# A grouped 1x1 convolution with GELU: six of the first twelve loads on a second DMA queue

## The chip, the cores and the metric

One Trainium2 chip, all 8 cores. Each core works on its own data, with no exchange. The metric is the device time in microseconds of the slowest core.

## The reference

```python
xr = jnp.transpose(x, (0, 2, 3, 1)).reshape(B, H, W, 4, 128)
out = jnp.einsum('bhwij,ijk->bhwik', xr, wc)
out = out.reshape(B, H, W, C).transpose(0, 3, 1, 2)
return jax.nn.gelu(x + out, approximate=False)
```

x is 8 x 512 x 128 x 128 and wc is 4 x 128 x 128, both float32. The 512 channels are four groups of 128; each pixel's group is multiplied by the group's 128 x 128 matrix, added to x, and put through GELU.

## The kernel before

A core has one group of channels of four images: 65,536 columns of 128 channels, in 16 tiles of 128 x 4096 (2 MB). SBUF has 12 slots of a tile each, and everything is done in place: TensorE multiplies a tile in chunks of 1024 columns into PSUM, VectorE adds the product to the tile, ScalarE applies GELU, and the slot is stored. SP issues the loads of tiles 0 to 11 and behind them, on the same queue, all stores. ACT's queue has the weights first and, after tile 11's GELU and once the store of tile 6 is done, the loads of tiles 12 to 15, each when its slot has been stored. SP holds back the stores from tile 8 on until tile 14 has landed.

Of the kernel before, what the change touches and what calls it, by code (L numbers as in the profile page):

```python
# [1 line left out]

# [3 lines left out]


BATCH, CHANNELS, HEIGHT, WIDTH = 8, 512, 128, 128
GROUPS = 4
C = CHANNELS // GROUPS  # L10
PIXELS = HEIGHT * WIDTH
CORES = 8
HALVES = CORES // GROUPS
IMAGES = BATCH // HALVES
COLUMNS = IMAGES * PIXELS


WIDE = 4096
TILES = COLUMNS // WIDE
SLOTS = 12  # L20

EMPTIED = 8

BANK = 512
CHUNK = 2 * BANK
CHUNKS = WIDE // CHUNK
PSUM_SLOTS = 4  # L30
DMA = 16


def build_program():
    nc = bass.Bass("TRN2", target_bir_lowering=False)  # L35
    fp32 = mybir.dt.float32
    GELU = mybir.ActivationFunctionType.Gelu
    ADD = mybir.AluOpType.add

    x = nc.dram_tensor("x", [TILES, C, WIDE], fp32, kind="ExternalInput").ap()  # L40
    wc = nc.dram_tensor("wc", [C, C], fp32, kind="ExternalInput").ap()
    out = nc.dram_tensor("out", [TILES, C, WIDE], fp32, kind="ExternalOutput").ap()

    with ExitStack() as ctx:
        weights = ctx.enter_context(nc.sbuf_tensor("weights", [C, C], fp32))
        slots = ctx.enter_context(nc.sbuf_tensor("slots", [C, SLOTS, WIDE], fp32))
        products = ctx.enter_context(nc.psum_tensor("products", [C, PSUM_SLOTS, CHUNK], fp32))

        def sem(name):
            return ctx.enter_context(nc.semaphore(name))  # L50

        weights_loaded = sem("weights_loaded")
        tile_loaded = [sem(f"tile_loaded_{t}") for t in range(TILES)]
        tile_stored = [sem(f"tile_stored_{t}") for t in range(TILES)]
        product_ready = sem("product_ready")
        sum_ready = sem("sum_ready")
        gelu_ready = sem("gelu_ready")

        def cells(t, first, width):
            return slots[:, t % SLOTS, first:first + width]  # L60

        block = ctx.enter_context(nc.Block())

        @block.sync
        def _(sp):
            def load(t):
                sp.dma_start(slots[:, t % SLOTS, :], x[t]).then_inc(tile_loaded[t], DMA)

            def store(t):
                sp.wait_ge(gelu_ready, (t + 1) * CHUNKS)  # L70
                sp.dma_start(out[t], slots[:, t % SLOTS, :]).then_inc(tile_stored[t], DMA)

            for t in range(SLOTS):
                load(t)
            for t in range(EMPTIED):
                store(t)
            sp.wait_ge(tile_loaded[TILES - 2], DMA)
            for t in range(EMPTIED, TILES):
                store(t)
            for t in range(TILES):  # L80
                sp.wait_ge(tile_stored[t], DMA)

        @block.tensor
        def _(pe):
            pe.wait_ge(weights_loaded, DMA)
            for t in range(TILES):
                pe.wait_ge(tile_loaded[t], DMA)
                for k in range(CHUNKS):
                    n = t * CHUNKS + k
                    if n >= PSUM_SLOTS:  # L90
                        pe.wait_ge(sum_ready, n - PSUM_SLOTS + 1)
                    for bank in range(0, CHUNK, BANK):
                        last = nc.tensor.matmul(products[:, n % PSUM_SLOTS, bank:bank + BANK],  # L93
                                                weights[:, :],
                                                cells(t, k * CHUNK + bank, BANK),
                                                start=True, stop=True)
                    last.then_inc(product_ready, 1)

        @block.vector
        def _(dve):  # L100
            for t in range(TILES):
                for k in range(CHUNKS):
                    n = t * CHUNKS + k
                    dve.wait_ge(product_ready, n + 1)  # L104
                    nc.vector.tensor_tensor(cells(t, k * CHUNK, CHUNK), products[:, n % PSUM_SLOTS, :],  # L105
                                            cells(t, k * CHUNK, CHUNK), ADD).then_inc(sum_ready, 1)

        @block.scalar
        def _(act):
            act.dma_start(weights[:, :], wc).then_inc(weights_loaded, DMA)  # L110
            for t in range(TILES):
                if t == SLOTS:
                    act.wait_ge(tile_stored[EMPTIED - 2], DMA)  # L113
                    for u in range(SLOTS, TILES):
                        act.wait_ge(tile_stored[u - SLOTS], DMA)  # L115
                        act.dma_start(slots[:, u % SLOTS, :], x[u]).then_inc(tile_loaded[u], DMA)
                for k in range(CHUNKS):
                    n = t * CHUNKS + k
                    act.wait_ge(sum_ready, n + 1)  # L119
                    nc.scalar.activation(cells(t, k * CHUNK, CHUNK), cells(t, k * CHUNK, CHUNK),  # L120
                                         GELU).then_inc(gelu_ready, 1)

    return nc


# [20 lines left out]
```

## Time and profile before

| | us |
|---|---|
| time, median of 3 (lowest to highest) | 205.67 (205.62 to 206.02) |
| the profiled execution: its time | 204.69 |
| its span, slowest core (all cores) | 202.9 (201.4 to 202.9) |
| PE busy | 136.1 (67%) |
| DVE busy | 78.4 (39%) |
| ACT busy | 68.8 (34%) |
| HBM read and written | 33.62 MB and 33.55 MB, 331 GB/s |

```profile
PE   0069999999999999999999200019999997000000
DMA  5999999999999999999999994999999999999993
```

Each digit is the busy share, in tenths, of one of 40 equal slices of the span (5.1 us each). The DMA line is the mean over the core's 16 DMA engines.

### The profile page before, as it was taken

How to read it: one execution, taken by the hardware profiler on the slowest of the kernel's cores; microseconds unless marked ns; L12 is line 12 of the kernel's file. 1: busy time of each engine (PE TensorE's matmuls, PEld its weight loads, DVE VectorE, ACT ScalarE, POOL GpSimd, SP SyncE). 2: the span in 40 equal slices, each digit the busy share in tenths (PEclk: the TensorE clock that was granted, in tenths of full speed). 3: DMA queues.
4: the chain of work that ended last, by engine and by line, in shares of the span. 5: the costliest groups of instructions: out<-in, count | busy, mean ns of one | idle time of the engine just before them, and what ended most of it. 6: DMA issues, size and time to landing. Idle time of an engine off the chain costs nothing.

```text
span 202.9 us, 968 instructions; the slowest of 8 cores (201.4 to 202.9 us)
## 1 busy us (share of the span) xinstructions
PE 136.1 (67%) x256; PEld 57.2 (28%) x256; DVE 78.4 (39%) x64; ACT 68.8 (34%) x65; POOL 0.2 (0%) x4
## 2 busy tenths in 40 slices
PE   0069999999999999999999200019999997000000
PEld 0024444444444444444444000004444442000000
DVE  0006665656556465565656300002655656000000
ACT  0006645455454544545455400001455454200000
POOL 0000000000000000000000000000000000000000
PEclk9999988888888888888888755556888888555555
DMA  5999999999999999999999994999999999999993
GB/s 185 312 317 313 362 339 326 339 339 346 352 371 317 338 357 417 400 355 349 358 355 352 355 333 145 271 291 287 339 329 426 339 358 358 362 339 346 362 349 161
DMA packets 4756, 67.23 MB, mean 331 GB/s; under 512 B 528, under 2 KB 656, under 8 KB 656
## 3 DMA queue, kind: packets, MB, share of 16 engines
q1 hardware_dynamic: 4032, 58.72, 82.3%
q10 hardware_dynamic: 720, 8.45, 13.6%
q8 instruction: 2, 0.03, 0.1%
q14 instruction: 2, 0.02, 0.0%
HBM read 33.62 MB, written 33.55 MB: 331 GB/s over the span
## 4 chain that ended last, share of the span: by engine, by line
PE 67%; DMA 11%; another core or an unknown queue 4%; DVE 1%; ACT 1%; issue 0%; ACTq 0%; DVEq 0%
PE products L93 67%; DMA slots<-x 6%; DMA weights<-wc 5%; DVE slots L105 1%; ACT slots L120 1%; DVEq L104 0%; ACTq L119 0%; ACTq L115 0%; ACTq L113 0%
## 5 line engine op out<-in xcount | busy, mean ns | idle before, releaser
L93 PE MATMUL products<-slots,weights 128*128 128x512 f32 x256 | 136.1, 704 | 35.2 <-DMA slots<-x 23.4
L105 DVE TENSOR_TENSOR slots<-products,slots 128x1024 f32<-128x1024 f32 x64 | 78.4, 1225 | 94.2 <-PE products L93 94.2
L120 ACT ACTIVATE slots<-slots 128x1024 f32<-128x1024 f32 x64 | 67.5, 1057 | 87.9 <-DVE slots L105 87.9
L93 PEld LDWEIGHTS products<-slots,weights 128*128 128x128 f32 x256 | 57.2, 225 | 113.0 <-issue 113.0
L120 ACT ACT_TABLE_LOAD x1 | 1.3, 1283 | 17.0 <-DVE slots L105 17.0
L35 POOL MEMSET const-bfloat16-1.0<- 128x1 bf16 x1 | 0.1, 102 | 0.0
L35 POOL MEMSET const-uint8-127<- 128x1 uint8 x1 | 0.1, 101 | 0.0
L35 POOL MEMSET const-float32-0.0<- 128x1 f32 x1 | 0.1, 99 | 0.5 <-issue 0.5
L35 POOL MEMSET const-float32-1.0<- 128x1 f32 x1 | 0.1, 98 | 0.0
## 6 DMA issues: line engine op xcount, KB each, us to landing
out<-slots SPq DMA_DIRECT2D x16, 2048.0 KB, 41.2
slots<-x SPq DMA_DIRECT2D x12, 2048.0 KB, 43.5
slots<-x ACTq DMA_DIRECT2D x4, 2048.0 KB, 21.6
weights<-wc ACTq DMA_DIRECT2D x1, 64.0 KB, 10.5
```

Source lines behind the costliest of these rows:

```text
L35: nc = bass.Bass("TRN2", target_bir_lowering=False)
L93: last = nc.tensor.matmul(products[:, n % PSUM_SLOTS, bank:bank + BANK], weights[:, :], cells(t, k * CHUNK + bank, BANK), start=True, stop ...
L105: nc.vector.tensor_tensor(cells(t, k * CHUNK, CHUNK), products[:, n % PSUM_SLOTS, :], cells(t, k * CHUNK, CHUNK), ADD).then_inc(sum_ready, 1)
L120: nc.scalar.activation(cells(t, k * CHUNK, CHUNK), cells(t, k * CHUNK, CHUNK), GELU).then_inc(gelu_ready, 1)
```

## The change

The loads of tiles 0, 2, 4, 6, 8 and 10 stay on SP's queue. Those of tiles 1, 3, 5, 7, 9 and 11 are issued by ACT, behind the weights and ahead of its first wait. Slots, semaphores, stores and the last four loads are as they were.

```diff
@@ sync
-            for t in range(SLOTS):
+            for t in range(0, SLOTS, 2):
                 load(t)
             for t in range(EMPTIED):
                 store(t)
@@ scalar
             act.dma_start(weights[:, :], wc).then_inc(weights_loaded, DMA)
+            for u in range(1, SLOTS, 2):
+                act.dma_start(slots[:, u % SLOTS, :], x[u]).then_inc(tile_loaded[u], DMA)
             for t in range(TILES):
                 if t == SLOTS:
                     act.wait_ge(tile_stored[EMPTIED - 2], DMA)
```

## Rows read from the trace of the kernel before

**Rows 1.** Busy time by stretch, core 1: stretch and length in us, then each engine

```profile
core 1: us, PE busy (x) PEld busy (x) DVE busy (x) ACT busy (x) POOL busy (x), PEclk, DMA share, GB/s
24.50:50.00 25.50, 25.50 (x50) 10.90 (x49) 14.69 (x12) 13.23 (x13) 0.00 (x0) 0.81 1.00 340
...
83.00:95.00 12.00, 12.00 (x25) 5.04 (x24) 6.99 (x6) 6.20 (x6) 0.00 (x0) 0.81 1.01 362
95.00:120.00 25.00, 17.94 (x35) 7.25 (x33) 11.38 (x10) 10.57 (x10) 0.00 (x0) 0.75 1.00 353
```

**Rows 2.** The chain that ended last: start us, length us, what

```profile
11.84 101.11 PE products L93 x192
...
115.42 8.58 another core or an unknown queue
```

**Rows 3.** The loads that SP issues (line 67), and their transfers

```profile
L67 SPq DMA_DIRECT2D slots<-x x12: 378/500/6897, 1.1 to 17.5; - x12
...
DMA to landing us min/median/max: 10.4/43.5/64.5
```

## The prediction

> Where the change acts the kernel is bound by its transfers. The DMA engines are fully busy from 5 us on, and the twelve loads, 25.2 MB, take until about 76 us at some 340 GB/s; the eight stores behind them run at 353 to 362 [rows 1]. TensorE, with 8.4 us a tile (101.11 for twelve), is slower than the 6.2 us that a tile's load takes, so it never waits for tiles 1 to 11. After tile 11 ScalarE waits 8.58 us more for the seventh store before it may issue the last four loads [rows 2]. This is the slack that the change can use up.
>
> The change removes no byte. SP's queue holds six loads and then the same stores; ACT's holds the weights and six loads. If the queues share the engines evenly, tile 0 lands where it did, 10.4 us after its issue [rows 3], since only the weights run beside it. Tiles 1 and 2 then travel side by side: tile 1 lands about 12.4 us after tile 0, near 23.8 us, not 17.6. TensorE is done with tile 0 near 20.4 us (four matmul records of 0.85 us and twelve of 0.43 from 11.84), so it waits some 3.4 us, once; tile 3, near 36, comes before it is wanted. ACT's six more issues, 0.5 us each [rows 3], are over by 5 us, long before its first work at 17. All later work of the engines shifts by 3.4 us, and 5.2 of the 8.58 us are left. The seventh store still ends when twelve loads and seven stores have passed, near 124 us, so the sum on the path is 0 from the issues, 0 from the wait, and only what the shared queues do to the transfer rate.
>
> The strongest way to slower: two interleaved streams of reads run 2% below 340 GB/s, which over 75 us adds 1.5 us, 207.2 us. The opposite, gaps of one queue filled by the other, is about as likely, for 204.6 us.
>
> I predict 205.6 us, within 204.4 to 207.0; faster 0.28, same 0.45, slower 0.27.

## The result, and the profile after

| | before | changed |
|---|---|---|
| median of 6 runs, us | 205.81 (205.56 to 206.08) | 208.83 (207.52 to 209.44) |
| ratio | | 1.014, 95% interval 1.012 to 1.016 |
| profiled execution: time, us | 204.69 | 209.24 |
| its spans, fastest and slowest core, us | 201.4 and 202.9 | 200.1 and 207.7 |

The kernel became 1.4% slower, 3.0 us. One of the six runs of the changed kernel was in the chip's slower state; the ratio leaves it out, and the median of the other five is 208.60 us. All cores of the changed kernel in the profiled execution, span and granted clock:

```profile
core 0: 207.3 us, clock 0.756
core 1: 203.3 us, clock 0.763
core 2: 203.5 us, clock 0.763
core 3: 206.0 us, clock 0.761
core 4: 207.7 us, clock 0.749
core 5: 207.4 us, clock 0.751
core 6: 204.1 us, clock 0.762
core 7: 200.1 us, clock 0.775
```

In this execution the cores lie within 7.6 us of each other, for 1.5 us in the profiled execution before. Over the timed runs the distance from the fastest to the slowest core is 7.5 us in the mean, for 2.6 before. The metric takes the slowest.

Busy time by stretch of the slowest core, core 4 (columns as in [rows 1]):

```profile
core 4: us, PE busy (x) PEld busy (x) DVE busy (x) ACT busy (x) POOL busy (x), PEclk, DMA share, GB/s
24.50:50.00 25.50, 24.73 (x45) 10.57 (x46) 12.25 (x10) 10.23 (x10) 0.00 (x0) 0.77 1.00 335
50.00:77.00 27.00, 27.00 (x52) 11.35 (x52) 15.92 (x13) 13.44 (x14) 0.00 (x0) 0.81 1.00 321
83.00:95.00 12.00, 12.00 (x25) 5.04 (x24) 6.95 (x6) 6.23 (x6) 0.00 (x0) 0.81 1.00 385
95.00:120.00 25.00, 24.27 (x47) 9.96 (x45) 14.49 (x13) 12.68 (x12) 0.00 (x0) 0.81 1.00 353
```

The kernel before moved in the second of these stretches, on its slowest core:

```profile
50.00:77.00 27.00, 27.00 (x52) 11.35 (x51) 15.92 (x13) 13.43 (x14) 0.00 (x0) 0.81 0.99 345
```

and on core 4 itself:

```profile
50.00:77.00 27.00, 27.00 (x53) 11.47 (x52) 15.61 (x14) 13.74 (x13) 0.00 (x0) 0.81 1.01 339
```

The DMA engines are as busy as before, DMA share 1.00, and move 321 GB/s instead of 339 to 345. Not all cores lose this much: the mean of the eight, from 50 to 70 us, is 326 GB/s for 341.5 before.

The chain that ended last on core 4 (start, length, what), which answers to [rows 2], and the loads that ACT issues, which answer to [rows 3]:

```profile
1.50 23.53 DMA slots<-x
25.03 0.25 issue
25.27 52.00 PE products L94 x96
...
79.81 48.10 DMA out<-slots
...
128.03 11.83 DMA slots<-x
139.87 0.24 issue
140.11 36.08 PE products L94 x64
```

```profile
L113 ACTq DMA_DIRECT2D slots<-x x6: 453/530/597, 1.5 to 4.2; - x6
```

The issues took 0.53 us each and were over by 5 us. Tile 1 landed at 25.03 on this core, and at 26.5 in the mean of the eight. But the chain does not run through TensorE up to tile 11: from 79.81 to 127.91 it is the stores on the queue. ScalarE had ended tile 11 at 121.75 and waited 6.2 us for store 6. In the mean of the eight cores it ended tile 11 at 122.6 (116.2 before) and waited 5.5 us (7.4 before). Store 6 landed at 127.9, not at 124.

Both traces also give, for every transfer, the arrival of sixteen signals. The Trainium skill, page "DMA: Bandwidth & Descriptors", section "Why a DMA increments its semaphore by 16 and not by 1", says that a transfer is spread over up to 16 DMA engines that finish independently and that each signals its own share; the traces agree, with sixteen arrivals each, at different times. First and last arrival, us from the start of the span, mean of the eight cores of the profiled executions:

```
                           tile 11's load  store of tile 6  store of tile 7  last store
before                       77.2 -  81.7   117.6 - 123.6      .. - 129.6     .. - 202.1
changed                      83.7 -  93.3   119.1 - 128.0      .. - 133.7     .. - 204.6
```

The first share of store 6 came 1.5 us later, the last one 4.4 us. The sixteen shares are 8.9 us apart for 6.0 before. On core 0 those of tile 11's load lie between 83.2 and 97.2, 14 us apart (4.0 before).

The time that the packets took, added up and shared over the 16 engines, is how long the engines were busy; the rest, up to the last landing, they stood idle. Mean of the eight cores of the profiled executions, us:

```
                             busy    idle    end     idle from 120 to 140
before                       195.7    6.4    202.1    1.4
changed                      196.1    8.5    204.6    3.5
```

Of the 2.5 us that the mean core lost in these two executions, 2.1 us are idle time of its DMA engines, all of it between 120 and 140 us, and 0.5 us are slower packets. These two executions lie further apart than the timed runs, whose mean core lost 1.05 us (table at the end of the experiments).

### The profile page after: what moved, and what is told of

Its sections match the earlier page's. It is cut to its first block, busy times and chain, and to the rows that moved or that the text cites. A ratio compares the mean times of both kernels' runs of the same rounds, so it can differ in the third digit from the quotient of the medians.

```text
span 207.7 us, 968 instructions; the slowest of 8 cores (200.1 to 207.7 us)
## 1 busy us (share of the span) xinstructions
PE 138.9 (67%) x256; PEld 58.1 (28%) x256; DVE 78.4 (38%) x64; ACT 68.8 (33%) x65; POOL 0.2 (0%) x4
## 4 chain that ended last, share of the span: by engine, by line
PE 42%; DMA 40%; DVE 1%; ACT 1%; issue 0%; ACTq 0%; DVEq 0%; SPq 0%
PE products L94 42%; DMA out<-slots 23%; DMA slots<-x 17%; DVE slots L106 1%; ACT slots L123 1%; ACTq L111 0%; DVEq L105 0%; ACTq L122 0%; ACTq L118 0%; ACTq L116 0%; SPq L71 0%
## 5 line engine op out<-in xcount | busy, mean ns | idle before, releaser
L94 PE MATMUL products<-slots,weights 128*128 128x512 f32 x256 | 138.9, 715 | 37.3 <-DMA slots<-x 24.6
L123 ACT ACTIVATE slots<-slots 128x1024 f32<-128x1024 f32 x64 | 67.5, 1057 | 92.1 <-DVE slots L106 91.9
L94 PEld LDWEIGHTS products<-slots,weights 128*128 128x128 f32 x256 | 58.1, 228 | 117.1 <-issue 117.1
```

## Experiments

The theory at first ("drift"): side by side, the queues let the DMA engines of a core get out of step, and ACT's wait for all sixteen shares of store 6 turns the lag of the last into idle time of the others. From 120 to 140 us the mean DMA share of the eight cores was 0.83, for 0.93 before. The rival ("rate"): two streams of reads are slower as such. From 14 to 72 us a 16 KB packet took 795 ns in the mean for 775.

### 1 and 2. Without ACT's wait for store 6, changed and before

```diff
                 if t == SLOTS:
-                    act.wait_ge(tile_stored[EMPTIED - 2], DMA)
                     for u in range(SLOTS, TILES):
                         act.wait_ge(tile_stored[u - SLOTS], DMA)
```

> The changed kernel without ACT's wait for the store of tile 6; each of the last four loads still waits for its own slot's store, so they are issued near 119 us, while stores 6 and 7 are still in the queue. Theory drift (with two queues the 16 DMA engines of a core get out of step, and the wait for the last engine of store 6 leaves the others empty, 2 us more idle than before between 120 and 140 us): that idle time goes, the time falls by about 3 us to near 206, and the distance to the same edit of the kernel before is 1.5 us or less. Rival rate (two streams of reads are slower as such, 795 ns a packet for 775): the time moves as in the same edit of the kernel before, and the distance stays near 3 us.

> The kernel before without ACT's wait for the store of tile 6. Both theories: a small move, some 1 us less at most (205), since only 1.4 us of the stretch 120 to 140 us are idle in it. It is the measure for the same edit of the changed kernel: drift expects a distance of 1.5 us or less between the two, rate one of about 3 us.

The changed kernel without the wait took 209.02 us, ratio to the kernel before 1.0141 (1.012 to 1.0161); the kernel before without it 206.37, ratio 1.0017 (1.0002 to 1.0032). The distance is 2.65 us, as the rate theory expected (3 us) and the drift theory did not (1.5 or less). The DMA share from 120 to 140 us went up to 1.00, and the time stayed. But the edit does more than take the idle time away: tile 12's load now runs beside stores 6 and 7, and the packets get slower. Store 6's last share landed at 130.3 in the mean for 129.4 in the other kernel. Engine time as above, us:

```
                             busy    idle    end
before, without the wait     199.0    4.4    203.5
changed, without the wait    198.5    5.9    204.4
```

In both kernels the edit takes away 2.0 to 2.6 us of idle time and adds 2.4 to 3.4 us of packet time. So the pair shows that dropping the wait does not win the loss back. It does not show that the idle time at the wait costs nothing.

### 3. The changed kernel, only tiles 1, 3 and 5 on ACT's queue

```diff
-            for t in range(0, SLOTS, 2):
+            for t in (0, 2, 4, 6, 7, 8, 9, 10, 11):
                 load(t)
-            for u in range(1, SLOTS, 2):
+            for u in (1, 3, 5):
```

> ACT issues only tiles 1, 3 and 5 at the start; SP issues 0, 2, 4, 6 to 11. Two queues read side by side until about 40 us, then one alone, and no load of ACT's meets a store of SP's. If side-by-side reads as such cost, in proportion: half of the 3 us is left, near 207.2. If the cost arises at the end of the loads, where SP's stores run beside ACT's last loads: near 205.8, as before.

It took 206.2 us, ratio 1.0004 (0.9986 to 1.0022): no loss beyond the noise is left, though its store 6 has all landed only at 124.9 us, 1.3 later than before (table below). Its waits of TensorE:

```profile
PE products L94 <- DMA slots<-x: 20.7, 2, 17.2
```

TensorE waited 3.5 us (20.7 less the 17.2 for tile 12) for tile 1, as in the changed kernel, where the same row reads

```profile
PE products L94 <- DMA slots<-x: 24.6, 2, 20.8
```

that is 3.8 us. The late start of TensorE is thus in a kernel that loses nothing.

### 4. The kernel before, only tiles 7, 9 and 11 on ACT's queue, issued after the GELU of tile 3

```diff
-            for t in range(SLOTS):
+            for t in (0, 1, 2, 3, 4, 5, 6, 8, 10):
                 load(t)
@@ scalar
             for t in range(TILES):
+                if t == 4:
+                    for u in (7, 9, 11):
+                        act.dma_start(slots[:, u % SLOTS, :], x[u]).then_inc(tile_loaded[u], DMA)
```

> SP issues tiles 0 to 6, 8 and 10 at the start; ACT issues 7, 9 and 11 after the GELU of tile 3, near 45 us. One queue until 45 us, then two, and ACT's last load meets SP's first store. If side-by-side reads as such cost, in proportion: near 207.2. If the cost arises where loads of one queue meet stores of the other: all of it, near 208.8, with the first and the last engine of tile 11's load 8 us apart or more (4.5 before).

It took 206.02 us, ratio 1.001 (0.9986 to 1.0034). Both times named are missed, and so is the distance between the shares of tile 11's load: 5.0 us in the mean (86.9 to 91.9), not 8 or more. Its cores lie nearly as far apart as those of the changed kernel (table below), but the mean core is faster than before.

### 5. The kernel before, both queues for each of the first twelve tiles, half the channels each

```diff
             def load(t):
-                sp.dma_start(slots[:, t % SLOTS, :], x[t]).then_inc(tile_loaded[t], DMA)
+                sp.dma_start(slots[:C // 2, t % SLOTS, :], x[t, :C // 2, :]).then_inc(tile_loaded[t], DMA)
@@ tensor
-                pe.wait_ge(tile_loaded[t], DMA)
+                pe.wait_ge(tile_loaded[t], 2 * DMA if t < SLOTS else DMA)
@@ scalar
             act.dma_start(weights[:, :], wc).then_inc(weights_loaded, DMA)
+            for u in range(SLOTS):
+                act.dma_start(slots[C // 2:, u % SLOTS, :], x[u, C // 2:, :]).then_inc(tile_loaded[u], DMA)
```

> The kernel before, but each of the first twelve loads is cut in two: SP's queue has channels 0 to 63 of every tile, ACT's channels 64 to 127 behind the weights. Two queues read side by side for as long as in the changed kernel, ACT's last loads still meet SP's first stores, but the tiles land in order and TensorE is never late. If two queues side by side for the whole load phase are the cause (drift of the engines, spread of the cores), it takes near 208.5, with the slowest core 2 us or more above the mean core. If the cause is that tiles land in pairs, late, or that two tiles 2 MB apart are read in step, it takes near 206.

It took 236.91 us, ratio 1.1496 (1.1448 to 1.1543), and says nothing on the question, since it brought a cost of its own, whose cause no run here separates. Core 5, two stretches of the load phase:

```profile
24.50:50.00 25.50, 24.30 (x47) 9.71 (x46) 13.98 (x13) 13.52 (x14) 0.00 (x0) 0.84 1.01 233
50.00:77.00 27.00, 25.07 (x48) 9.97 (x47) 14.55 (x12) 11.77 (x13) 0.00 (x0) 0.81 1.01 235
```

Transfers to 64 partitions, two at a time, move 235 GB/s where transfers to 128 partitions move 340, with the same 16 KB packets. The page "SBUF — State Buffer" of the Trainium skill, section "Can I just issue two DMAs to hit both halves?", says that two transfers can't be fused into one over all 128 partitions; this run agrees, with 235 GB/s for 340. No run here has one such transfer by itself.

### 6. The changed kernel with tile 11's load back on SP's queue

```diff
-            for t in range(0, SLOTS, 2):
+            for t in (0, 2, 4, 6, 8, 10, 11):
                 load(t)
-            for u in range(1, SLOTS, 2):
+            for u in (1, 3, 5, 7, 9):
```

> The changed kernel with tile 11's load given back to SP, behind tile 10: ACT's queue is empty before SP's first store, so loads of one queue meet no stores of the other, while the queues still read side by side until near 70 us. If the time is lost where ACT's last load meets SP's first stores: near 206. If it is lost by the length of the side-by-side reads (31 and 40 us of them in the two runs with three tiles cost nothing clear, 80 us cost 3): near 208.

It took 206.28 us, ratio 1.0023 (0.9998 to 1.0049): one load of six moved back gives back 2.5 of the 3.0 us. The shares of tile 11's load are 5.8 us apart in the mean for 9.6, and store 6 has all landed at 125.6 for 128.0.

### 7. The changed kernel, the weights on Pool's queue

```diff
+        @block.gpsimd
+        def _(pool):
+            pool.dma_start(weights[:, :], wc).then_inc(weights_loaded, DMA)
@@ scalar
-            act.dma_start(weights[:, :], wc).then_inc(weights_loaded, DMA)
             for u in range(1, SLOTS, 2):
```

In the changed kernel ACT's queue runs one tile behind SP's, since the weights' packets take their turns first; so tile 11's load takes turns with SP's store 0. Here it does not.

> The changed kernel with the weights loaded from the Pool engine's queue. ACT's queue still has all six odd tiles, from its very start, so the queues read side by side as long as in the changed kernel, but ACT's is no longer one tile's turns behind SP's: tiles 10 and 11 land together and SP's stores meet no load of ACT's on the same DMA engine. If the time is lost where ACT's last load and SP's first stores take turns: near 206.2, and tile 11's last landing near 86 us (93 in the changed kernel). If it is lost by the amount of side-by-side reads: 208 or more.

It took 207.53 us, ratio 1.0089 (1.0056 to 1.0122), between the two numbers. Tile 11 landed at 84.7 us in the mean, with tile 10. By the ratios 0.9% of the 1.4% stay, 1.8 us, and 1.1 us go with those turns. Its tile 0 lands near 20 us, 8 later than before, since it shares with tile 1; by the chain of its slowest core the stores are still what ends last, so this did not set the time there. It is still a second thing that the edit changes:

```profile
82.64 44.32 DMA out<-slots
127.08 11.29 DMA slots<-x
```

### 8. The kernel before, only tile 11 on ACT's queue, issued after the GELU of tile 6

```diff
-            for t in range(SLOTS):
+            for t in range(SLOTS - 1):
                 load(t)
@@ scalar
             for t in range(TILES):
+                if t == 7:
+                    act.dma_start(slots[:, 11, :], x[11]).then_inc(tile_loaded[11], DMA)
```

> The kernel before with one load moved: tile 11's is issued by ACT, after the GELU of tile 6, near 72 us. There are no side-by-side reads before that, but that load takes turns with SP's first stores, as in the changed kernel. If that meeting costs by itself: near 208. If it costs only on top of engines that have drifted apart for 75 us of side-by-side reads (the run with tiles 7, 9 and 11 on ACT from 48 us on had the meeting and took 206.0): near 206.

It took 206.87 us, ratio 1.0045 (1.0021 to 1.0069): the turns between that one load and SP's first stores cost about 0.9 us here. The mean rate of the eight cores from 70 to 90 us was 342.5 GB/s; it was 375.5 before, where all reads end and then all stores begin. Core 6, where before had 379:

```profile
70.00:90.00 20.00, 20.00 (x40) 8.51 (x39) 11.94 (x10) 9.97 (x10) 0.00 (x0) 0.81 0.99 333
```

Its engine time is 198.1 us busy and 5.1 idle; with the weights on Pool's queue it is 197.0 and 6.2; before, it was 195.7 and 6.4. In both, the loss is slower packets and not idle time. In the changed kernel it is the other way round (196.1 and 8.5). So its traces do not look like the sum of these two.

### What the runs say together

The first two columns are means over the timed runs (5 of the changed kernel, 53 of the kernel before, 8 to 10 of each of the others): the mean span of the eight cores and the span of the slowest. The last two are of the profiled executions: the mean time at which the first and the last share of store 6 landed.

```
                              mean core  slowest  difference   store 6, first - last
before                          203.10    204.23     1.13        117.6 - 123.6
tiles 1, 3, 5 on ACT            203.07    204.45     1.38        118.1 - 124.9
tiles 7, 9, 11 on ACT, late     202.01    204.50     2.49        117.5 - 125.6
tile 11 on ACT, late            203.74    205.21     1.47        119.6 - 124.4
changed, tile 11 back on SP     203.05    204.88     1.83        118.0 - 125.6
changed, weights on Pool        203.88    206.30     2.42        118.2 - 125.9
changed                         204.15    207.12     2.97        119.1 - 128.0
```

The last share of store 6 does not order the times by itself: three kernels have it between 125.6 and 125.9 us, two of them took 206.0 and 206.3 us, and the third 207.5.

## Why the prediction was wrong

It forecast no change, 205.6 us (204.4 to 207.0). The kernel took 208.83 us, 1.4% more.

**The main cause** is the last load on ACT's queue, tile 11's. The weights went first on that queue, so its loads run one tile behind those of SP's queue, and its last one is read while SP's first stores are written. The DMA engines of a core were out of step by then: the sixteen shares of tile 10's load landed 9.3 us apart in the mean, for 4.6 before. With this one load put back on SP's queue, behind tile 10, and the other five left on ACT's, the kernel took 206.28 us (ratio to before 1.0023, 0.9998 to 1.0049): 2.5 of the 3.0 us are gone. Most of what was lost is lost by the slowest core and not by all. Its span grew from 204.23 to 207.12 us: 1.05 us of that is the mean core (203.10 to 204.15), and 1.84 us is the distance from the mean core to the slowest (1.13 to 2.97). In the profiled executions 2.1 of the 2.5 us that the mean core lost are idle time of its DMA engines between 120 and 140 us, where ACT waits for the seventh store.

**What it is made of is in part argued.** Two parts were tried alone. Loads of two queues side by side, without the turns between tile 11 and the stores (the weights on a third queue, all six loads on ACT's), took 207.53 us, 0.9% more than before (0.56 to 1.22). The turns alone, one late load on ACT's queue, took 206.87 us, 0.45% more (0.21 to 0.69). The sum is about the 1.4%. But the first of these kernels also had its first tile 8 us late, five loads side by side cost only 0.2%, and three late loads that meet the stores as well cost nothing clear. And in both kernels the loss is slower packets (DMA engines busy 197.0 and 198.1 us, for 195.7 before) with no more idle time than before, while the changed kernel has 2.1 us more of idle time and 0.5 of slower packets. So that the two add up to the loss is not shown.

**Steps that held.** The forecast said that the six issues cost nothing: they took 0.53 us each and were over by 5 us. It said that TensorE would wait once, for tile 1, and that this is free. Tile 1 landed at 25.0 us on the slowest core and at 26.5 in the mean (23.8 was forecast), and TensorE waited 3.8 us on the slowest core (3.4 forecast). A kernel with tiles 1, 3 and 5 on ACT's queue has the same wait of TensorE, 3.5 us, and took 206.2 us, as before (ratio 1.0004, 0.9986 to 1.0022). That the late start of TensorE is free was right.

**A number that fits by luck.** The forecast let all later work shift by 3.4 us, so that 5.2 of the 8.58 us that ScalarE waits for the seventh store would be left; 6.2 us were left on the slowest core. But ScalarE ended tile 11 at 122.6 us in the mean for 116.2, a shift of 6.4 us: TensorE began tile 1 5.3 us later, and needed 1.1 us more from there to the end of tile 11. Had the seventh store landed near 124 us, as forecast, 1.4 us would have been left in the mean and 2.2 on the slowest core. The wait is as long as it is only because the store came late as well.

**The step that failed** is that "the seventh store still ends when twelve loads and seven stores have passed, near 124 us". It takes the DMA engines for one pipe. They are sixteen, and a store has ended when the last of them has brought its share. The first share of this store came at 119.1 us for 117.6 before, only 1.5 us later; the last came at 128.0 for 123.6. The sum had a term for the rate and none for the lag of the last engine, nor for the lag of the slowest core behind the others. The lag was there before the change: the forecast has the twelve loads done near 76 us, and in the kernel before the first share of tile 11 landed at 77.2 us and the last at 81.7. A late last share does not set the time alone: with tile 11 back on SP's queue this store has all landed at 125.6 us, 2.0 later than before, and the time is nearly as before. The page "DMA: Bandwidth & Descriptors" of the Trainium skill says in the section "Queues, rings and completion order" that each of the engines takes turns between its queues, and the landings agree: tiles 1 and 2 landed within 0.3 us of each other, and so did tile 11 and store 0, on every core. The forecast used the turns to time tile 1, and left them out at the other end of the load phase, where they put a read beside the first stores.

**The rival was mis-sized.** The strongest case for slower was named as side-by-side reads at 2% less than 340 GB/s, 1.5 us, 207.2 us; the stated range ended below it, at 207.0. The mean of the cores fell by 1.5% between 25 and 50 us (332 for 337 GB/s) and by 4.5% between 50 and 70 (326 for 341.5). Single cores fell by more: the slowest had 307 from 50 to 70 us, for 333 before on the same core. But a low rate there is not the only way to be late. Another core of the same execution kept 333 GB/s in that stretch, got its seventh store only at 131.3 us, and ended 0.4 us ahead of the slowest.

**What did not settle it.** ACT waits for the whole of the seventh store before it issues the last four loads, and the DMA engines are less busy around it than before (mean share 0.83 for 0.93 from 120 to 140 us). Without this wait the changed kernel took 209.02 us and the kernel before 206.37: nearly the same distance, 2.65 us. So the loss is not won back by dropping the wait. But without it the next load runs beside the stores, and the packets take 2.4 to 3.4 us more of engine time, about as much as the idle time that goes. Whether the idle time would cost nothing if it went by itself is not shown.

**What stays open.** The two parts are not a plain sum. With tiles 7, 9 and 11 on ACT's queue from 48 us on, the last load takes turns with the stores as well, the slowest core is 2.49 us behind the mean one, and yet the kernel took 206.02 us, because its mean core was 1.1 us faster than before. In that kernel ACT's tile starts in the middle of SP's, while in the changed kernel tiles u and u + 1 are read in step; whether this is what spares it was not tried. With tile 11 back on SP, five loads are still read side by side, and the ratio was only 1.0023 (0.9998 to 1.0049), less than the 1.0089 with six and the weights on a third queue, whose tile 0 also landed 8 us later. How the cost grows with the number of such loads is not settled. Nor do the runs show why engines that take turns between two queues drift apart. That the memory is shared by two cores each is stated by the Trainium skill, page "HBM Reference", section "Specifications (TRN2)"; no run here has one core of a pair at work without the other. A run with each tile cut in two halves of 64 channels, to have two queues and tiles in order, took 236.91 us (235 GB/s in the load phase, for 340) and decides nothing.

## What to carry to other kernels

When the DMA engines are fully busy, a second queue brings no bandwidth (326 GB/s for 341.5 here), and it takes away order: in one queue reads end before stores begin, in two they take turns wherever one queue is behind, if only by the weights' packets. Look at when the last of the sixteen shares of a transfer lands and at the slowest core, and not at mean rates alone. If two queues are wanted, keep the last load on the queue of the stores: that left 0.2% of the 1.4% here. To let both queues end their loads together was not enough; it left 0.9%.

## What was not expected of the hardware

- Loads to 64 partitions, two at a time from two queues, moved 235 GB/s, where loads to 128 partitions moved 340, with packets of 16 KB in both.
- Between 12 and 110 us the kernel before has no packet over 2.8 us on any core. The changed kernel has 27, up to 5.5 us, and they come on several queues and cores at once: two of 4.5 and 4.6 us on core 0 at 51 to 52 us, and two of 4.4 and 4.3 us on core 1 at the same time from its own start. With tile 11 back on SP there are 31 and with only tiles 1, 3 and 5 on ACT 19, in kernels that lose little or nothing. So they go with reads side by side, and are not by themselves the loss. With tiles 7, 9 and 11 on ACT, late, there are 4.
- Where reads take turns with stores, the two queues get unequal packet times, and which one is slow differs from kernel to kernel. In the changed kernel, from 77 to 84 us, SP's packets took 611 to 649 ns in the mean of a core and ACT's reads 788 to 1001 ns, on all eight cores. With only tile 11 on ACT's queue, in the same stretch, SP's took 790 to 1008 ns and ACT's reads 718 to 798. Before, with one queue, all took 615 to 632 ns.
- In that last kernel, with only tile 11's load beside the first stores, the even cores moved 331 to 334 GB/s from 70 to 90 us and the odd ones 350 to 355. The kernel before has no such split (371 to 382), and neither has the changed one. It is one execution, and no run here says why.
